# Building the one-hot of the message stage tile by tile: tensor_scalar in place of scalar_tensor_tensor

### What is the reference?

```python
w = relu(edge_feature @ W_fc1) @ W_fc2
w0, w1, w2, w3, w4 = split(w, [64, 128, 160, 192], axis=-1)
xs, xv = s[dst], v[dst]                                   # gather
out0a = w0 * xs
out0b = w3 * (einsum('emi,ei->em', xv, sh1) * INV_SQRT3)
out1a = (w1 * xs)[:, :, None] * sh1[:, None, :]
out1b = w2[:, :, None] * xv
out1c = w4[:, :, None] * (cross(xv, sh1[:, None, :]) * INV_SQRT2)
agg = segment_sum(concatenate([...]), src, num_segments=N) / DENOM
```

### What was edited?

Both message stages use this function. One instruction wrote the one-hots of both tiles, comparing a row of node numbers plus the step's first node (a scalar for each partition) with the edges' keys, which it read as a tensor broadcast along the row. Now each tile has an instruction of its own; the key is its second scalar for each partition, and the second instruction raises the semaphore.

```diff
-                dve.scalar_tensor_tensor(
-                    hot[s % HOTS][:, :, 0, :], wide(g.iota_n[:, :], ST_TILES, P), g.base_node[:, bass.ds(u, 1)],
-                    rows[s % RING][:, :, l.key_at:l.key_at + 1].bitcast(F32).to_broadcast([P, ST_TILES, P]),
-                    ALU.add, ALU.is_equal).then_inc(hot_ready, 1)
+                for k in range(ST_TILES):
+                    ins = dve.tensor_scalar(hot[s % HOTS][:, k, 0, :], g.iota_n[:, :], g.base_node[:, bass.ds(u, 1)],
+                                            rows[s % RING][:, k, l.key_at:l.key_at + 1].bitcast(F32), ALU.add, ALU.is_equal)
+                ins.then_inc(hot_ready, 1)
```

### What does the profiler show before the change?

One profiled execution on the slowest core, in us unless ns is written; L12 is line 12 of the kernel. 1 busy time (PEld: TensorE's weight loads), 2 busy tenths in 40 slices (PEclk: granted clock), 3 DMA queues, 4 the chain that ended last, 5 costly groups with the idle time before them and its releaser, 6 DMA issues. The chain is left out here.

```text
span 10227.7 us, 207058 instructions
## 1 busy us (share of the span) xinstructions
PE 7440.1 (73%) x42552; PEld 6132.8 (60%) x42552; DVE 7185.8 (70%) x20162; ACT 5283.6 (52%) x16585; POOL 7154.8 (70%) x7101
## 2 busy tenths in 40 slices
PE   5655665557777777777777777677788888888868
PEld 3333333326666666666666666455677777777767
DVE  7555555556666666666666666666799889999963
ACT  3444444435555555555555555333566666666643
POOL 4777777777777777777777777455677777777740
PEclk7555555558888888888888887888899999999999
DMA  2222222225554544444444448444555555555575
GB/s 89 90 90 90 90 90 89 90 85 136 137 138 136 137 137 137 137 137 136 136 136 137 135 137 125 121 137 138 142 152 153 151 151 153 152 152 152 152 114 176
DMA packets 854456, 1321.87 MB, mean 129 GB/s; under 512 B 253428, under 2 KB 655092, under 8 KB 854260
## 3 DMA queue, kind: packets, MB, share of 16 engines
q0 software_dynamic: 339456, 670.10, 24.7%
q1 hardware_dynamic: 469284, 606.08, 21.3%
q10 hardware_dynamic: 45648, 44.94, 1.6%
HBM read 868.56 MB, written 918.54 MB: 175 GB/s over the span
## 5 line engine op out<-in xcount | busy, mean ns | idle before, releaser
L1506 ACT ACTIVATE hot_m<-hot_m,rows_m 128x128 f32<-128x128 f32 x11232 | 3484.0, 389 | 2537.6 <-DVE hot_m L1624 2505.6
L1394 POOL DMA_INDIRECT feat_m<-feat_tab,rows_m x3744 | 3800.9, 1015 | 1389.9 <-issue 1012.1
L1485 PE MATMUL bank<-prod_m,hot_m 128*128 128x96 f32 (+1 forms) x14976 | 2417.2, 328 | 1058.4 <-DVE prod_m L1645 1049.5
L1485 PEld LDWEIGHTS bank<-prod_m,hot_m 128*128 128x128 f32 x14976 | 2295.0, 231 | 1375.2 <-issue 1320.1
L1485 PE MATMUL pair<-prod_m,hot_m 128*128 128x160 f32 x14976 | 2263.9, 304 | 494.7 <-DVE prod_m L1645 414.0
L1485 PEld LDWEIGHTS pair<-prod_m,hot_m 128*128 128x128 f32 x14976 | 2064.1, 190 | 695.0 <-issue 695.0
L1645 DVE TENSOR_TENSOR prod_m<-rows_m,feat_m 128x192 f32<-128x192 f32 x5616 | 1561.6, 319 | 735.3 <-DMA feat_m<-feat_tab,rows_m 728.6
L608 POOL DMA_INDIRECT sorted_rows<-rows_e,place_e x1664 | 1669.4, 1003 | 533.1 <-issue 525.2
L1411 POOL DMA_INDIRECT sorted_rows<-later_m,place_m x1248 | 1268.2, 1016 | 380.3 <-issue 354.7
L1638 DVE TENSOR_TENSOR prod_m<-rows_m,feat_m 128x128 f32<-128x128 f32 x3744 | 917.9, 286 | 205.4 <-DMA feat_m<-feat_tab,rows_m 196.0
L1673 DVE SCALAR_TENSOR_TENSOR acc_m<-acc_m,same_block,bank 128x449 f32<-128x449 f32 x936 | 635.3, 679 | 422.2 <-PE bank L1485 413.8
(11 more groups left out here) (237 smaller groups left out, 8013.0 us busy)
## 6 DMA issues: line engine op xcount, KB each, us to landing
agg_tab<-acc_m SPq DMA_DIRECT2D x936, 320.0 KB
rows_m<-sorted_rows SPq DMA_DIRECT2D x936, 229.0 KB
agg_tab<-acc_m SPq DMA_DIRECT2D x936, 224.5 KB
rows_m<-sorted_rows SPq DMA_DIRECT2D x936, 197.0 KB
feat_m<-feat_tab,rows_m POOLq DMA_INDIRECT x3744
turned_m<-in_turned ACTq DMA_DIRECT2D x159, 256.0 KB
agg_s<-agg_tab SPq DMA_DIRECT2D x98, 320.0 KB, 2.7
sorted_rows<-rows_e,place_e POOLq DMA_INDIRECT x1664, 2.4
```

The lines of the kernel that those rows point to most:

```text
L1394: pool.indirect_dma_start(out=feat[s % RING][:, k, :], out_offset=None, in_=g.feat_tab[l.n], in_offset=bass.IndirectOffsetOnAxis(ap=rows[s ...
L1485: mm = pe.matmul(dst, hot[s % HOTS][:, k, q, :], rhs, start=(k == 0 and col == 0), stop=(k == ST_TILES - 1), skip_group_check=True)
L1506: ins = act.activation(hot[s % HOTS][:, k, 1 + q, :], hot[s % HOTS][:, k, 0, :], ACT.Copy, scale=rows[s % RING][:, k, l.sh_at + q:l.sh_at ...
```

### What were the times without the change?

| | before |
|---|---|
| time, median of 3 runs | 10241.91 us |
| the profiled execution's own time | 10229.47 us |
| its span | 10227.7 us |
| mean granted TensorE clock | 0.817 |
| busy, share of the span | PE 73%, DVE 70%, ACT 52%, POOL 70% |

### Faster or slower?

Slower: a run takes 1.8% more time than it did.

| | before | after |
|---|---|---|
| time, median | 10240.0 us (8 runs) | 10417.88 us (8 runs, 10401.1 to 10433.32) |
| ratio to before, 95% interval | | 1.0176 [1.0165, 1.0187] |
| span of the profiled execution | 10227.7 us | 10402.1 us |
| layer 0's message stage, first to last one-hot | 4076.8 us | 4222.8 us |
| layer 1's message stage, first to last one-hot | 2721.4 us | 2744.8 us |

The change made the kernel 1.8% slower.

The account below looks back on a forecast made before the run. The prediction took layer 1's message stage as bound most nearly by VectorE, with slack in layer 0. It summed about 10242 + 19 (VectorE's time) + 10 (TensorE's wait), less some slack, to 10263 us, range 10195 to 10340 us.

Parts of the forecast that it names:

- slower as the likeliest side: Whole kernel: chance 0.42 of slower by over 0.2%, against 0.31 within 0.2% and 0.27 faster by over 0.2%.
- these two estimates: Both message stages: the two new instructions hold VectorE for 0.48 us and give the second result after 0.57 us.
- 0.46 us as what the old instruction holds: Both message stages: the removed one-hot instruction holds VectorE for 0.46 us before the products start.
- a loss of 0.02 us a step: Both message stages: VectorE is held 0.48 us in place of 0.46 us each step.
- The row of 278 ns: Profile row of a one-element tensor_scalar with two scalars for each partition, cited because a second scalar costs something more.
- The first term: Layer 1's message stage: 936 steps of 0.02 us of VectorE's time, 19 us if all counts.
- The second term: Layer 1's message stage: later one-hots lengthen TensorE's short wait for ScalarE, put at 10 us more.
- In layer 0 VectorE has slack: Layer 0's message stage: VectorE is busy 1291.03 of 1900 us, so nothing or a few us are counted.
- a sum of 29 us less some slack: Whole kernel: layer 1's 19 us and 10 us added to about 10242 us, less some slack taken up.
- The strongest way to the other side: Free second scalar: VectorE held 0.40 us, 0.06 less a step; some 35 us show, 10207 us; no chance of its own.

### Why was the prediction wrong?

The prediction was 10263 us, in a range of 10195 to 10340 us, with slower as the likeliest side; the kernel took 10417.88 us. The side was right and the size missed by 155 us, because the place and the mechanism were others.

*What the new instructions cost VectorE.* The prediction said that two of them hold VectorE for 0.48 us and give the second result after 0.57 us. They hold it for 0.51 us and give it after 0.60 us, so these two estimates held within 0.03 us. The difference to before did not. The prediction took 0.46 us as what the old instruction holds, from one place, and got a loss of 0.02 us a step. Where nothing is waited for the old instruction holds VectorE for 0.40 us, so the loss is 0.11 us a step, and the result comes 0.12 us later, not 0.09. The row of 278 ns that stood for the price of a second scalar reads its element from a matmul's result and not from a tile like these, so it does not show that price, and no run isolated it.

*Layer 1.* The prediction called this stage bound most nearly by VectorE and put 19 us there for VectorE's time and 10 us for TensorE waiting longer for ScalarE's scaled one-hots. The stage got 23 us longer (2721.4 to 2744.8 us). The size was near by luck. The first term was too small, as 936 steps of 0.11 us are 103 us, and most of that did not show: VectorE's waits for TensorE, for one, fell from 91.5 to 62.1 us over the stage. The second term wasn't there: TensorE's wait for ScalarE fell from 58.9 to 32.6 us. That VectorE's time sets this stage is not shown either. With the new instructions reading uneven rows, which holds VectorE 0.12 us a step longer still, the stage took 2730.0 us, less than with the change.

*Layer 0.* This is the step that failed: "In layer 0 VectorE has slack", and so nothing or a few us were counted there, out of a sum of 29 us less some slack. VectorE did have slack, but GpSimd had none. In the stretch from 3800 to 5700 us it was busy 1457.46 us, and the 0.30 us between two of its 1453 indirect DMAs fill the rest. A busy share of 77% with a fixed pause behind each instruction is a bound engine. The prediction took what the change costs there from VectorE's idle time alone and never asked who set the pace. The stage got 146 us longer.

*What the prediction had no term for.* The main cause of the measured loss is that GpSimd's indirect DMAs get longer when VectorE's products stand directly behind the new instructions: from 1004 to 1052 ns in the mean over 3120 in layer 0, which is 150 us. Of those that started inside such a run with at least 0.35 us of it left, 331 of 396 were held until its last product was done, up to 0.9 us beyond their usual 0.98 us; before it was 42 of 308. What the held ones took beyond the usual time rose from 12.6 to 201.1 us. A break shows that it is the run without a gap that does this. With nothing added to the change but a wait of VectorE for its own one-hots ahead of the products, the mean fell to 990 ns, layer 0's stage from 4222.8 to 4037.0 us and the kernel to 10202.34 us, below the time of before. The same wait in the kernel before brought only 20 us (10216.64 us). With two instructions of the old form, which hold VectorE as long as the new ones, and without the wait, the kernel took 10281.95 us: so about 42 us of the 178 us belong to having two instructions, 34 of them in layer 0, where GpSimd was shut out 159 of 329 times, and 136 us to their being tensor_scalar.

*The fast mode as the cause* was my first reading of the trace, and it fell. With the node numbers read in 5 rows of 26, tensor_scalar was slower (0.319 us from start to start, against 0.258 with 2 rows of 65), and GpSimd was shut out just the same: 1061 ns in the mean, 10420.22 us. The Trainium skill, page "VectorE: DVE Perf Modes", section "What auto-detection actually checks", has the mode that takes two elements at a time from one SBUF source depend on the outermost non-unit dimensions of source and destination being both even or equal; 5 rows read and 2 written are neither. By the page's clock of 0.96 GHz (section "Specifications") the half of 130 elements that this mode saves is 0.068 us, an estimate, and the measured 0.061 us is near it.

*A run of instructions, and not one alone.* In runs that began after a break GpSimd was held up too, but little: with the break a gather that began in a product with 0.26 us left took 1.09 us in place of 0.98, and none of 1489 took over 1.18 us. The Trainium skill, page "SBUF — State Buffer", section "Who interferes with whom", says that a VectorE instruction with two SBUF inputs contends with a GpSimd instruction that reads SBUF, that one with at most one SBUF input outside the two-port modes doesn't, and that one in a two-port mode does, for the whole instruction. The trace agrees for the products, which have two SBUF inputs. By that rule alone one-hots with one tensor input, read in uneven rows, would hold GpSimd up less than the old form with its two inputs, and each product behind them for its own time. The measurement decides otherwise: behind them 393 of 394 were shut out to the end of the run, behind the old instruction 42 of 308. So here the hold-up spans a run of instructions, and what stands ahead of the run matters.

The strongest way to the other side, the second scalar being free and the kernel at 10207 us, did not occur: from start to start the instruction takes 0.257 us, not 0.20.

*Left open:* why a run of products behind tensor_scalar mostly shuts GpSimd out (331 of 396) and one behind two scalar_tensor_tensors less often (159 of 329). A tensor_scalar of two elements behind the old one-hot did so 110 of 311 times. No run kept the two large tensor_scalars and took their scalars from constants in place of memory, or varied the length of the run of products. Nor is it known what set layer 1's 23 us.

### What carries over to other kernels?

For each stage add to an engine's busy time the fixed pause behind each of its instructions before calling it idle: GpSimd at 77% busy with 0.30 us behind every indirect DMA was the bound. Where GpSimd is the bound, look at the spread of its instructions and not at the mean, and line up the long ones with VectorE's timeline. A run of VectorE instructions with two inputs that follows others without a break can lock it out, and a wait in VectorE's stream, at a place where VectorE has slack, can make the kernel faster (by 216 us for the changed kernel, by 20 us for the kernel before).

### What did the runs show of the hardware?

- An indirect DMA on GpSimd, usually 0.98 us, that starts during VectorE's tensor_tensor takes up to 0.2 us more where the run of them began after a break (none of 1489 over all eight kernels took over 1.18 us). In a run of four that follows a tensor_scalar pair without a break, it is held to the end of the whole run and ends 0.82 to 0.94 us after it: 331 of 396, against 42 of 308 behind the one scalar_tensor_tensor.
- Two tensor_scalars of 128 float elements with two scalars from memory take 0.257 us each from start to start, two scalar_tensor_tensors of the same size 0.263 us: the form with one tensor input was no real gain in VectorE's time at this size. With 130 elements in uneven rows tensor_scalar took 0.319 us.
- A wait that adds 0.12 us to VectorE's order cost layer 1 nothing, although VectorE is its busiest engine: the stage went from 2744.8 to 2733.4 us, and the gathers' mean there from 1082 to 969 ns.
